# Mixed values in two banks, feed-forward low parts on GpSimd, and a last batch by row tiles, in an attention block of 16 batches

## The edit

The cross stage's mixed values alternate between `avps[0]` and `avps[1]` for their first seven halves, and the second hidden tile waits for the sixth transposition. The eight low parts of the feed-forward weights move from VectorE to GpSimd, some slots later. The gated stage uses a second bank for turned rows from batch index 7 (before 9), and the second bank pair from index 9, the tenth (before 11). The last batch's tanh, gating, finish and store are done by row tiles of 128 rows.

```diff
-    ND, GV, LONE_H, LONE_XO = 3, 4, 9, 11
+    ND, GV, LONE_H, LONE_XO = 3, 4, 7, 9
...
-    SOLO_S, SOLO_T = VS * 6, V * 4
+    SOLO_S, SOLO_T, SOLO_A = VS * 6, V * 4, 7
+    mixed_bank = lambda m: avps[m % 2] if m < SOLO_A else av_ps
...
-            for c in range(B):
+            for c in range(B - 1):
                 if c + ND < B:
                     load_gated(c + ND)
                 store(c)
-            for v in stored:
-                sp.wait_ge(v, 16 * (B // 2))
+            for qt in range(QT):
+                sp.wait_ge(g_fin, B + qt)
+                sp.dma_start(out[B - 1][:, qt, :], fin[(B - 1) % 2][:, qt, :]).then_inc(stored[(B - 1) % 2], 16)
+            sp.wait_ge(stored[0], 16 * (B // 2))
+            sp.wait_ge(stored[1], 16 * (B // 2 - 1 + QT))
...
                 pe.wait_ge(c_exp, 2 * rr + 2)
-                if rr == 0:
-                    pe.wait_ge(s_tr, 2 * B - 1)
+                m = rr // 2
                 if ro == 0:
-                    atleast(pe, c_tr, rr // 2)
+                    if m < 2:
+                        pe.wait_ge(s_tr, 2 * B - 1 + m)
+                    atleast(pe, c_tr, m - 1 if m < SOLO_A else m)
                 for i in range(4):
-                    last = mt(av_ps[32 * i:32 * i + 32, ro * S:ro * S + S], vc[c % NSTK][:, 4 * r + i, :],
+                    last = mt(mixed_bank(m)[32 * i:32 * i + 32, ro * S:ro * S + S], vc[c % NSTK][:, 4 * r + i, :],
...
                 if n == 0:
                     pe.wait_ge(c_wl, 2 * KT)
                     pe.wait_ge(c_exp, SOLO_T)
-                    pe.wait_ge(s_tr, 2 * B)
+                if n == 1:
+                    pe.wait_ge(c_tr, SOLO_A - 1)
...
                     last = mt(xo(c)[:, qt * 2 * D:(qt + 1) * 2 * D], p_turned[c % 2][:, qt, :], gvv[c % ND][:], start=False, stop=True,
                               skip_group_check=True)
-                last.then_inc(g_xo, 1)
+                    if c == B - 1 or qt == QT - 1:
+                        last.then_inc(g_xo, 1)
...
+            def gate_tanh_last(qt):
+                act.wait_ge(g_xo, B + qt)
+                atleast(act, g_gated, B - 2)
+                nc.scalar.activation(gate[(B - 1) % 2][:, qt, :], xo(B - 1)[:, qt * 2 * D + D:(qt + 1) * 2 * D], ACT.Tanh,
+                                     scale=0.5).then_inc(g_fact, 1)
...
-                nc.vector.transpose(tr[0][:], av_ps[:]).then_inc(c_tr, 1)
+                nc.vector.transpose(tr[0][:], mixed_bank(n)[:]).then_inc(c_tr, 1)
...
-                if n in (-1, 0, 2, 3) and s in (3, 7):
-                    weight_low((-1, 0, 2, 3).index(n) * 2 + s // 7)
...
+            def last_rows(qt):
+                c = B - 1
+                dve.wait_ge(g_fact, B + qt)
+                atleast(dve, g_fin, c - 1)
+                nc.vector.scalar_tensor_tensor(gated[c % 2][:, qt, :], gate[c % 2][:, qt, :], 1.0, xo(c)[:, qt * 2 * D:qt * 2 * D + D],
+                                               ALU.add, ALU.mult).then_inc(g_gated, 1)
+                dve.wait_ge(g_gated, B + qt)
+                dve.wait_ge(g_h, B)
+                atleast(dve, stored[c % 2], 16 * (c // 2))
+                n = QT * c + qt
+                nc.vector.scalar_tensor_tensor(fin[c % 2][:, qt, :], gated[c % 2][:, qt, :], half_mask[:, n:n + 1], t.res[:, n, :],
+                                               ALU.mult, ALU.add).then_inc(g_fin, 1)
...
+            def weight_low(i):
+                src, w, hi, lo = pieces[i]
+                pool.wait_ge(c_wh, i + 1)
...
+                    pool.wait_ge(s_on, 2 * B)
+                    pool.wait_ge(s_nt, 2 * B)
+                nc.gpsimd.tensor_tensor(lo, src, f32(hi), ALU.subtract).then_inc(c_wl, 1)
...
+                if n in (-1, 0, 2, 3) and s in (6, 7):
+                    weight_low((-1, 0, 2, 3).index(n) * 2 + s - 6)
```

More of the change, by code:

```diff
@@ L1451, in gated_slot @@
                         gated_one()
-                    gate_tanh(e - 2)
+                    if e - 2 < B - 1:
+                        gate_tanh(e - 2)
+                    if e - 2 == B - 1:
+                        for qt in range(QT):
+                            gate_tanh_last(qt)
                     p_copy(e - 1)
@@ L1602, in centred2 @@
                                                    ALU.mult).then_inc(c_z2, 1)
[L1604 to L1614, removed]
             def deviation(c):
@@ L1839, in gated_slot @@
                         gated_constants()
-                    finish(e - 3, 0)
+                    if e - 3 < B - 1:
+                        finish(e - 3, 0)
+                    if e - 3 == B - 2:
+                        finish(e - 3, 1)
                 if k == 1:
-                    gate_x(e - 2)
+                    if e - 2 < B - 1:
+                        gate_x(e - 2)
+                    if e - 2 == B - 1:
+                        for qt in range(QT):
+                            last_rows(qt)
                     gated_maxes(e)
-                if k == 2:
+                if k == 2 and e - 3 < B - 2:
                     finish(e - 3, 1)
@@ L1969, in cross_o_low @@
                 nc.gpsimd.tensor_tensor(ol[:], o[0][:], f32(oh[:]), ALU.subtract).then_inc(c_ol, 1)
+            def weight_low(i):
+                src, w, hi, lo = pieces[i]
+                pool.wait_ge(c_wh, i + 1)
+                if i == 0:
+                    pool.wait_ge(s_wl, 2)
+                if i == 2 * KT:
+                    pool.wait_ge(s_p3, B)
+                    pool.wait_ge(stacked[2], 16 * 12 * (B // NSTK))
+                    pool.wait_ge(stacked[3], 16 * 12 * (B // NSTK))
+                    pool.wait_ge(s_on, 2 * B)
+                    pool.wait_ge(s_nt, 2 * B)
+                nc.gpsimd.tensor_tensor(lo, src, f32(hi), ALU.subtract).then_inc(c_wl, 1)
             def hidden_low(n):
```

## What the kernel has to compute

```python
h = layernorm(x + multihead(x, x, x, sa_wq, sa_wk, sa_wv, sa_wo, causal=True), ln1_g, ln1_b)
h = layernorm(h + multihead(h, encoding, encoding, ca_wq, ca_wk, ca_wv, ca_wo, causal=False), ln2_g, ln2_b)
ff = relu(h @ ff_w1.T + ff_b1) @ ff_w2.T + ff_b2
x = layernorm(h + ff, ln3_g, ln3_b)
# gated attention over the same context
qp, kp, vp = x @ Wq + bq, ctx @ Wk + bk, ctx @ Wv + bv
w = softmax(einsum('bqd,bkd->bqk', qp, kp) / sqrt(256))
y = einsum('bqk,bkd->bqd', w, vp)
gate = concatenate((qp, y), -1) @ Wg + bg
out = y * mask * sigmoid(gate) + x
```

## Where the time went without the edit

| | |
|---|---|
| median of 3 runs | 816.09 us (814.78 to 816.56) |
| the profiled execution | 814.99 us, its span 812.6 us |
| TensorE matmul busy | 762.6 us, 94% |
| VectorE busy | 550.9 us, 68% |
| ScalarE busy | 517.4 us, 64% |
| GpSimd busy | 460.0 us, 57% |
| mean granted clock of TensorE | 0.978 |
| chain that ended last | TensorE 51%, issue 14%, VectorE 11%, GpSimd 10%, ScalarE 5% |

### Its profile

One profiled execution on the slowest core, in us unless ns is written; L12 is line 12 of the kernel. 1 busy time (PEld: TensorE's weight loads), 2 busy tenths in 40 slices (PEclk: granted clock), 3 DMA queues, 4 the chain that ended last, 5 costly groups with the idle time before them and its releaser, 6 DMA issues.

```text
span 812.6 us, 19616 instructions
## 1 busy us (share of the span) xinstructions
PE 762.6 (94%) x7072; PEld 624.1 (77%) x7072; DVE 550.9 (68%) x1221; ACT 517.4 (64%) x1224; POOL 460.0 (57%) x582
## 2 busy tenths in 40 slices
PE   6998999999999998889699999999999999999986
PEld 4786778888877776556467889888888888988864
DVE  4435777878788988866878666686668544663453
ACT  5432466656565556555777888888777887855542
POOL 2403477767767676563346566656565588556330
PEclk9999999999999999896979999999999999999998
DMA  9687677987577674344322222222220100011132
GB/s 286 173 262 183 148 135 126 157 138 133 106 132 132 103 110 99 83 115 99 72 58 56 57 57 57 57 53 57 55 46 7 46 2 6 27 56 50 50 96 79
DMA packets 105304, 76.49 MB, mean 94 GB/s; under 512 B 43261, under 2 KB 101967, under 8 KB 104947
## 3 DMA queue, kind: packets, MB, share of 16 engines
q1 hardware_dynamic: 101850, 72.36, 41.7%
q10 hardware_dynamic: 3360, 2.90, 1.2%
HBM read 25.49 MB, written 11.42 MB: 45 GB/s over the span
## 4 chain that ended last, share of the span: by engine, by line
PE 51%; issue 14%; DVE 11%; POOL 10%; ACT 5%; DMA 1%; ACTq 0%; POOLq 0%; DVEq 0%
PE a_misc L89 11%; PE a_s L1039 5%; PE a_pair L89 5%; POOL c_hidden L1979 4%; PE a_pair L827 4%; PE a_s L803 4%; PE a_pair L845 4%; PE a_s L801 3%; PE a_pair L1126 3%; PE a_pair L1138 3%; DVE a_nm L1480 2%; PE a_s L1097 2%; DVE c_z L1590 1%; PE a_pair L999 1%; PE a_pair L848 1%
## 5 line engine op out<-in xcount | busy, mean ns | idle before, releaser
L1205 ACT ACTIVATE a_pT<-a_pair 128x512 f32<-128x512 f32 x192 | 113.7, 597 | 79.8 <-PE a_pair L827 72.4
L1979 POOL TENSOR_TENSOR c_hidden<-c_hid,c_hidden 128x256 fp32r<-128x256 f32 x128 | 94.5, 738 | 120.6 <-ACT c_hidden L1369 120.5
L1480 DVE TENSOR_REDUCE a_nm<-a_s 128x2 f32<-128x512 f32 (+1 forms) x192 | 126.9, 677 | 44.8 <-PE a_s L803 44.2
L1039 PE MATMUL a_s<-c_w,c_hidden 128*128 128x256 f32 x768 | 118.4, 293 | 0.7 <-DVE res L1731 0.7
L1335 ACT ACTIVATE a_pT<-a_pair 77x512 f32<-77x512 f32 x128 | 75.2, 589 | 64.4 <-PE a_pair L984 63.7
L1886 POOL TENSOR_SCALAR_AFFINE_SELECT a_pT<-a_pT 128x256 f32<-128x256 f32 (+1 forms) x192 | 91.4, 495 | 21.8 <-ACT a_pT L1205 21.4
L89 PE MATMUL a_pair<-c_fxh,c_w 128*128 128x256 f32 x512 | 99.9, 288 | 1.0 <-ACT c_hid L1361 1.0
L1039 PEld LDWEIGHTS a_s<-c_w,c_hidden 128*128 128x128 f32 x768 | 99.0, 190 | 1.7 <-issue 1.4
L1655 DVE TENSOR_REDUCE a_nm<-a_s 128x5 f32<-128x385 f32 (+1 forms) x96 | 55.3, 577 | 50.6 <-PE a_s L961 50.4
L89 PEld LDWEIGHTS a_pair<-c_fxh,c_w 128*128 128x128 f32 x512 | 79.3, 191 | 1.2 <-ACT c_hid L1361 1.2
L827 PE MATMUL a_pair<-a_sq,a_sk 98*128 98x256 bf16 (+1 forms) x512 | 75.1, 250 | 4.4 <-ACT a_pT L1205 3.7
(11 more groups left out here) (259 smaller groups left out, 1984.1 us busy)
## 6 DMA issues: line engine op xcount, KB each, us to landing
a_sq<-a_parts SPq DMA_DIRECT2D x96, 128.0 KB, 4.3
a_sk<-a_parts SPq DMA_DIRECT2D x96, 128.0 KB, 4.3
a_sq<-c_parts SPq DMA_DIRECT2D x96, 128.0 KB
x<-in_xT SPq DMA_DIRECT2D x16, 256.0 KB, 5.0
res<-in_x SPq DMA_DIRECT2D x16, 256.0 KB, 5.2
out<-g_fin SPq DMA_DIRECT2D x16, 256.0 KB, 2.1
a_sk<-kc_parts SPq DMA_DIRECT2D x96, 38.5 KB
g_vv<-vv_rows SPq DMA_DIRECT2D x16, 154.0 KB
```

What stands on the lines that cost most here:

```text
L1039: last = mt(down[:, qt * D:(qt + 1) * D], (hh, hl)[x](m)[:, qt * P:(qt + 1) * P], w2(y, m), start=m == 0 and qt == 0 and i == 0, stop=m == ...
L1205: nc.scalar.activation(pT[g % NPT][:], stps[g % 2][:], ACT.Exp).then_inc(s_exp, 1)
L1480: nc.vector.tensor_reduce(nm[c % 2][:, QT * heads[0] + qt:QT * heads[-1] + qt + 1:QT], sps[g % 2][:].rearrange("p (h k) -> p h k", h=len(h ...
L1979: nc.gpsimd.tensor_tensor(hl(m), hid[n % NHID][:], f32(hh(m)), ALU.subtract).then_inc(c_hl, 1)
```

## Timing with the edit

The edit hardly moved the run time (-0.32%).

| | before | after |
|---|---|---|
| median | 816.2 us (814.6 to 816.63, 8 runs) | 813.01 us (811.67 to 814.22, 8 runs) |
| ratio, with 95% interval | | 0.9968 (0.9955 to 0.9981) |
| the profiled execution, its span | 814.99 us, 812.6 us | 812.12 us, 809.2 us |

The medians differ by 3.2 us, 0.39%; the ratio, which is a figure of its own and not the quotient of the medians, makes it 0.32% or 2.6 us (1.6 to 3.7). 5.3 us were forecast. The time lies in the stated range, but the gain is only five to six tenths of the forecast one.

What follows compares the result with a forecast made beforehand. TensorE was taken to bound the kernel, though not everywhere in the overlap. Overlap 2.5, gate product 2.0 and end 1.1 summed to 5.6 us, from 816.1 to 810.5; it predicted 810.8 us, range 807.5 to 814.8.

Steps and rivals of the forecast that it cites:

- TensorE bounds the kernel, but idles in the stretch where the causal and cross stages overlap: Causal and cross overlap: TensorE busy only 14.45 to 17.49 us of 20, VectorE nearly as busy; the gated tail is dense.
- The second bank pair from the tenth gated batch wins 2.0 us: Gated stage: one gate product waited 2.1 us for VectorE's gating; with the earlier pair it need not, 2.0 us won.
- By row tiles the end is about 1.1 us shorter: End: first tile's work runs beside the last matmuls, leaving half each of tanh, gating and finish; about 1.1 us less.
- The earlier second bank for turned rows changes nothing by itself: Gated stage: using the second bank for turned rows earlier should by itself change nothing.
- Two banks remove most of the wait for the transposition: Overlap: mixed values waited 4.0 us for VectorE to transpose their only bank; two banks remove most of that.
- Low parts off VectorE; overlap 2.5 us in all: Overlap: eight low parts leave VectorE, the first 0.81 us on the chain; with the banks 4.8 us, half counted, 2.5.
- GpSimd's operations might pass into the chain: Overlap: GpSimd's new operations precede causal selects and query parts, adding 9 us, 822.0 us in all; slower given chance 0.06.
- The granted clock may move: Overlap: the granted clock, down to 0.77 before, may move the time by some us either way.

## Looking back

### Why the prediction was only partly right

- **TensorE bounds the kernel, but idles in the stretch where the causal and cross stages overlap.** Right: it was busy 14.45 to 17.49 us of 20 there before, 14.76 and 16.26 after.
- **The second bank pair from the tenth gated batch wins 2.0 us, because the gate product need not wait for the gating before it. This step failed, and it is the largest miss: it gave 0.3 to 0.4 us.** The wait of 2.1 us went, and a wait of 1.4 us came at the next gated scores. Their folded keys are loaded by a queue that first issues the store of an earlier batch, and that store waits for VectorE, which is held by the last deviations, the very thing that had held the gating. So the same delay reached TensorE by a second way. Counted between the casts of the turned rows of the twelfth and the fourteenth gated batch, the kernel before took 13.0 us, the changed one 12.7 and 12.6, and 13.0 again with nothing but the banks put back late. With the loads issued one batch earlier it took 11.5, and the wait was 0.43 us; up to the tanh of the fifteenth batch that kernel was 2.0 us shorter than the one before, so the forecast 2.0 was there to be had, behind the order of the loads. The prediction asked what the matmul waits for next to its own semaphores, not what the next matmuls' data hang on. In the profiles of two kernels with a wait of 1.5 us at the scores (both overlap changes undone, and the low parts put back) the granted clock fell behind it, to a mean of 0.78 and 0.88 over 10 us, and from the twelfth batch to the tanh of the fifteenth they were 3.0 and 1.4 us slower than the kernel before.

  The 2.35 us from the issue of the 78 KB load of the keys to the scores couldn't be hidden, as TensorE had work for only 0.9 us of them. The Trainium skill, "DMA: Bandwidth & Descriptors", section on the anatomy of one DMA (written for another issuing path), puts the fixed part of a transfer at about 2.0 us. The 2.35 us here agree in size.
- **By row tiles the end is about 1.1 us shorter.** Right: 1.3 us in the first pair of profiles. From the tanh of the fifteenth batch to the span's end it takes 8.7 to 8.8 us in all seven profiles that have the row tiles, with or without the other changes, against 10.0 in the four without.
- **The earlier second bank for turned rows changes nothing by itself.** Open: the banks were put back late only both at once, so the 0.3 to 0.4 us belong to it and to the second pair together.
- **Two banks remove most of the wait for the transposition.** It went from 4.0 to 0.4 us, but no time can be seen from it. With two banks alone the kernel took 816.6 us, 1.0007 of the kernel before. With one bank put back the profile's overlap (from the last exponentials of the fourteenth causal batch to those of the sixth cross batch) took 131.9 us, with two and all else alike 132.0 to 133.3. TensorE then waited at the transposition of the shifts instead (0.4 us with one bank, 3.6 with two). The timed runs with one bank put back, 815.1 us, 0.9974 of before (0.9947 to 1.0), neither confirm nor exclude a small gain of the second bank.
- **Low parts off VectorE; overlap 2.5 us in all.** Open in size. The six profiles with the low parts on GpSimd have overlaps of 131.9 to 133.3 us (mean 132.6), the five with them on VectorE 133.1 to 137.3 (mean 134.8): 2.2 us. But the granted clock differs with them: it was 0.86 to 0.90 in four of the five, and 0.91 in five of the six. At 0.91 the one profile with the low parts on VectorE took 133.1 us, and the five others 131.9 to 133.0, so 0.1 to 1.2 us less. Whether the low parts on VectorE bring the clock down or chance did is not shown. Timed runs contradict each other: with the low parts put back the kernel took 817.0 us, 4 us more than the changed one, but four of its ten runs were as fast as the changed kernel; low parts alone on the kernel before took 816.3 us, no gain; and the changed kernel without either overlap change was at 0.9965 of before, no worse than the whole change at 0.9968 and 0.997.
- **GpSimd's operations might pass into the chain.** They didn't: 1.27 us each, 10.2 in all, and the longest overlap with them, 133.3 us, is within 0.2 of the shortest without. The Trainium skill, "GPSIMD Engine Reference", section Engine selection, has two-input elementwise work about twice as slow there as on VectorE; 1272 against 687 ns, 1.85 times, agrees.
- **The granted clock may move.** It did, by more than the overlap's changes are worth: the overlap was reached up to 4.4 us apart by kernels that are equal up to there.

The main cause of the measured gain (3.2 us by the medians, 2.6 by the ratio), as far as it is shown: 1.3 us from the last batch by row tiles and 0.3 to 0.4 us from the gated stage's earlier banks, both the same in every profile in which the clock stayed at full speed there. The other 1.0 to 1.5 us, with an interval of more than 1 us to either side, would have to come from the overlap. The profiles put it to the low parts or to a granted clock that happened to be higher, the timed runs neither confirm nor exclude it, and so it stays open.

### What to carry to other kernels

A wait that is removed only pays if the next operations' data don't hang on the same late engine: follow its product to every consumer, and through the order of a DMA queue too, where a store that waits holds up the loads behind it. When a clock or start-up scatter of several microseconds is in a kernel, compare the same operation's start in two traces, set the granted clock of the stretch beside it, and take more than one profile of each kernel, before a stage is said to be shorter.

### What the runs showed of the hardware

The first 100 us are the same program in all these kernels, yet their profiles differ by up to 4.5 us at its end. Most of it goes with the granted clock. Between 60 and 80 us, before and then the kernel with the loads first:

```profile
60.00:80.00 20.00, 17.48 (x120) 13.35 (x120) 10.89 (x23) 5.42 (x11) 6.36 (x7) 1.00 0.68 183
```

```profile
60.00:80.00 20.00, 18.00 (x104) 13.03 (x104) 10.50 (x22) 5.10 (x10) 6.36 (x7) 0.82 0.68 186
```

104 matmuls instead of 120 in the same 20 us, at a clock of 0.82. TensorE is idle for 2.5 us of this stretch before. Of the 11 profiles of the same code here, the clock there was 0.82 to 0.87 in six, 0.91 in one and 1.00 in four. The recorded clock doesn't tell all: with both overlap changes undone it was 1.00 all through the first 100 us, and yet that kernel reached the overlap 1.7 us later than the one before.

Behind a wait of 1.48 us in the gated stage, eight matmuls took 3.41 us instead of 1.73, and the granted clock over 10 us was 0.78; a wait as long in another kernel was followed by 0.88, and in three other profiles the clock stayed at 1.00. The Trainium skill, "TensorE: Matmul & The Clock Gate", section on oscillation, tells of idle gaps between bursts of matmuls after which the clock falls and the next burst starts slow. The waits in its example are longer, about 3 to 5 us; here 1.48 us was followed by the same fall, though not each time.
